# Context blocks requested three blocks ahead instead of two in a cross-attention layer

**Profiler page.** The page is one execution under the profiler, slowest core; times in us unless marked ns, Lnnn a source line. Parts: engine busy times, 40 slices in busy tenths (PEclk is TensorE's granted clock), DMA queues, the critical chain, the costliest instruction groups (busy, mean ns, idle before and its releaser), DMA issues.

```text
span 2218.3 us, 40235 instructions
## 1 busy us (share of the span) xinstructions
PE 2070.7 (93%) x15011; PEld 1582.7 (71%) x15011; DVE 1519.5 (68%) x1548; ACT 1071.1 (48%) x1266; POOL 135.7 (6%) x47
## 2 busy tenths in 40 slices
PE   6999999999999999999999999999999999993977
PEld 5777777777777777777777777777777777761965
DVE  5666676676666776666767667676766767677766
ACT  2444554555554555555555545555554545552540
POOL 5100000000000000000000000000000000003661
PEclk8999999999999999999999999999999999995978
DMA  5444443444334444344433444334433444354120
GB/s 164 110 105 104 117 102 87 120 104 109 105 96 116 104 107 105 93 120 104 104 104 96 121 104 101 104 97 123 104 96 104 102 123 103 94 164 154 77 76 10
DMA packets 111653, 234.74 MB, mean 106 GB/s; under 512 B 20065, under 2 KB 21761, under 8 KB 104321
## 3 DMA queue, kind: packets, MB, share of 16 engines
q1 hardware_dynamic: 111618, 234.29, 40.2%
HBM read 77.95 MB, written 0.54 MB: 35 GB/s over the span
## 4 chain that ended last, share of the span: by engine, by line
PE 57%; SPq 16%; DMA 11%; DVE 7%; ACT 6%; issue 3%; ACTq 0%; DVEq 0%
PE ps L567 19%; SPq L366 15%; PE ps L564 13%; PE ps L594 11%; DMA staging<-in_ctx 10%; PE ps L606 8%; ACT arena L899 4%; DVE k_split L1101 2%; ACT k_split L906 1%; PE ps L782 1%; PE ps L838 1%; DVE arena_r L1281 1%; PE ps L760 1%; DVE ctx_split L1095 1%; DMA arena<-in_wq 1%
## 5 line engine op out<-in xcount | busy, mean ns | idle before, releaser
L1116 DVE TENSOR_TENSOR arena<-arena 128x1024 f32<-128x1024 f32 x784 | 960.4, 1225 | 349.5 <-ACT arena L899 307.9
L899 ACT ACTIVATE arena<-ps 128x1024 f32<-128x1024 f32 x784 | 757.1, 1024 | 460.3 <-PE ps L594 379.8
L567 PE MATMUL ps<-ctx_split,w_split 128*128 128x512 f32 x2352 | 584.4, 398 | 0.0
L564 PE MATMUL ps<-w_split,ctx_split 128*128 128x512 f32 x2352 | 570.2, 391 | 0.0
L594 PEld LDWEIGHTS ps<-q_stack,k_stack 97*128 97x128 f32 x3136 | 412.1, 190 | 178.6 <-ACT arena L899 86.6
L594 PE MATMUL ps<-q_stack,k_stack 97*128 97x256 f32 x3136 | 476.2, 292 | 56.0 <-ACT arena L899 55.2
L567 PEld LDWEIGHTS ps<-ctx_split,w_split 128*128 128x128 f32 x2352 | 439.5, 193 | 84.8
L564 PEld LDWEIGHTS ps<-w_split,ctx_split 128*128 128x128 f32 x2352 | 428.5, 188 | 81.2
L606 PE MATMUL ps<-arena 128*32 128x256 f32 x6272 | 379.9, 382 | 0.0
L606 PEld LDWEIGHTS ps<-arena 128*32 128x32 f32 x6272 | 183.3, 109 | 169.4 <-issue 67.7
L906 ACT ACTIVATE k_split<-ps,small 128x512 fp32r<-128x512 f32 x196 | 135.0, 689 | 297.9 <-PE ps L567 297.9
(11 more groups left out here) (203 smaller groups left out, 624.5 us busy)
## 6 DMA issues: line engine op xcount, KB each, us to landing
k_stack<-k_split SPq DMA_DIRECT2D x1176, 128.0 KB, 2.4
staging<-in_ctx SPq DMA_DIRECT2D x49, 1024.0 KB, 4.8
wup<-in_wup SPq DMA_DIRECT2D x1, 4096.0 KB, 16.1
wgate<-in_wgate SPq DMA_DIRECT2D x1, 4096.0 KB, 14.2
wdown<-in_wdown SPq DMA_DIRECT2D x1, 4096.0 KB, 24.6
wup<-in_wproj SPq DMA_DIRECT2D x2, 2048.0 KB, 10.3
wgate<-in_wproj SPq DMA_DIRECT2D x1, 2048.0 KB, 8.0
oproj<-in_oproj SPq DMA_DIRECT2D x1, 2048.0 KB, 13.4
```

What stands on the lines that cost most here:

```text
L564: mm = pe.matmul(ps[:, bank, :], c_sb[:, b[1], s, c, n * P:(n + 1) * P], w_sb[:, 2 + w, c, :], start=(i == 0), stop=(i == len(terms) - 1))
L567: mm = pe.matmul(ps[:, bank, :], w_sb[:, w, c, n * P:(n + 1) * P], c_sb[:, b[1], s, c, :], start=(i == 0), stop=(i == len(terms) - 1))
L899: act.activation(probs[:, s % 4], ps[:, 2 * (s % 2):2 * (s % 2) + 2, :], ACT.Exp, scale=SCALE).then_inc(exp_done, 1)
L1116: v.tensor_tensor(acc[:, HG * g:HG * (g + 1), :], acc[:, HG * g:HG * (g + 1), :], probs[:, s % 4], ALU.add).then_inc(summed, 1)
```

**Timings so far.**

| what | value |
|---|---|
| time, median of 3 runs | 2219.5 us (2218.13 to 2221.45) |
| the profiled execution | 2219.89 us, span 2218.3 us |
| TensorE matmul busy | 2070.7 us, 93% of the span |
| VectorE, ScalarE busy | 1519.5 us (68%), 1071.1 us (48%) |
| mean granted TensorE clock | 0.97 of full |
| context loads in the loop | 47 from the block loop's line, 1 MB each |

**Reference program.**

```python
qh = _split_heads(q @ w_q.T + b_q)        # q: layernorm(x), 256 x 512
kh = _split_heads(k @ w_k.T + b_k)        # k = v = ctx_1024, 25088 x 512
vh = _split_heads(v @ w_v.T + b_v)        # 16 heads of 32
scores = jnp.einsum('bhqd,bhkd->bhqk', qh, kh) / jnp.sqrt(jnp.float32(d_k))
attn = jax.nn.softmax(scores, axis=-1)
out = jnp.einsum('bhqk,bhkd->bhqd', attn, vh)
...
return out @ w_o.T + b_o
```

**Patch.** The load is split off into a function of its own. Step b requests block b+3 and not b+2, and waits until block b+1, which held that half of `staging`, has been split. The block that no step requests any more, block 2, is requested once ahead of the loop. The rest of the order of SyncE's queue stays, and the last three steps are written out, since one fewer of them loads.

```diff
-                def move_block(b, first, last, load):
+                def load_context(b):
+
+                    sp.wait_ge(ctx_lo_done, CT * (r.count(b) - 1))
+                    sp.dma_start(staging[:, b[1]], ctx_rows(b)).then_inc(ctx_loaded[b[1]], 16)
+
+                def move_block(b, load):
                     if load:
-                        sp.wait_ge(ctx_lo_done, CT * (r.count(b) + 1))
-                        sp.dma_start(staging[:, b[1]], ctx_rows(after(b, 2))).then_inc(ctx_loaded[b[1]], 16)
-                    if not last:
-                        for two in range(G // 2):
-                            stack_keys(r, after(b), two)
-                over_blocks(sp, move_block)
+                        load_context(after(b, 3))
+                    for two in range(G // 2):
+                        stack_keys(r, after(b), two)
+
+                load_context((1, 0))
+                move_block((0, 0), True)
+                with sp.Fori(0, LOOPS - 1) as i:
+                    move_block((i, 1), True)
+                    move_block((i + 1, 0), True)
+                move_block((LOOPS - 1, 1), True)
+                move_block((LOOPS, 0), False)
+                move_block((LOOPS, 1), False)
```

**After the run.** The edit saved 4.1% of the run time.

The changed kernel takes 2127.55 us (median of 4 runs, 2126.67 to 2128.76) where the kernel before takes 2219.23 us in the same comparison: a ratio of 0.9586, 95% interval 0.9569 to 0.9603, or 91.7 us less. The span of the profiled execution falls from 2218.3 to 2126.4 us.

What follows compares the result with a forecast made beforehand. TensorE was taken to bound the block loop, except for one stretch per block; removing 46 waits x 1.94 us = 89 us gave 2130.5 us from 2219.5 us. Predicted 2131 us, range 2122 to 2149 us.

Steps and rivals of the forecast that it cites:

- The limit of the loop: TensorE's block loop: without waits one quarter of a block takes 9.46 us, so four take 37.84 us.
- The new wait of the load: SyncE's wait for the split of block b+1: ends in the last quarter of step b-1, where key stacking waits already.
- The sum: Whole block loop: 46 waits x 1.94 us = 89 us saved, from 2219.5 to 2130.5 us.
- The hidden part: ScalarE's wait for the context load, 4.36 us each: about 2.4 us hidden, 1.94 us not.
- The place of the stall: Where TensorE's surplus of 1.94 us per block was said to sit: in the first quarter.
- The reason given for why the load is covered: Context load: its data is used a whole step, some 38 us, later, so the 4.79 us landing is covered.
- The strongest way to fail: TensorE gets a lower clock without pauses, or a hidden wait replaces the old; within 0.2% 0.03, slower 0.01.
- hidden wait: V product on the context split, or scores on stacked keys, in each block; at 1.94 us time stays 2219.5 us.

**Why the forecast of 2131 us came out, and which of its steps did not.**

The cause of the 91.7 us: in the kernel before, the load of each context block was issued behind twelve key transfers and landed after ScalarE, which splits the block, wanted it; the exponentials queued behind that split held TensorE's next scores back. ScalarE waited 46 times, 4.36 us in the mean. With the change it waits never, and TensorE's step falls to 37.84 us. That it is the landing against ScalarE's need was shown by moving the load in SyncE's queue, with the lookahead of the change given back: put second among the last twelve key transfers of a step, the kernel took 2127.85 us, the same as the change; put behind all twelve it took 2199.1 us (one run). From there to the 2219.8 us of the kernel before, in the same comparison, it is another 20.7 us: in the kernel before, the branch of SyncE's loop stands ahead of every second load and makes its wait longer, and behind eight of these longer waits TensorE's clock fell.

- The limit of the loop, a dense chain of TensorE with four quarters of 9.46 us, was read rightly from the stretches without a wait, and it is what the kernel after runs at. The new wait of the load, for the split of an earlier block, cost nothing, as was forecast: no one waits for a load any more.
- The sum, 46 waits of 1.94 us each, gave 89 us; measured were 91.7 us. The size held, but its picture of one equal cost per step did not: 1.94 us came from one period of the trace. With the load behind eight of the twelve key transfers, ScalarE waited 3.81 us and a step was 1.14 us longer than 37.84 us, so 2.67 us of a wait cost nothing, and 46 x (4.36 - 2.67) = 78 us are plain waiting. Another 13 us are a lower clock, a term that the sum hadn't: eight of the 46 steps were 1.6 us longer, for example by a K product that took 4.50 us instead of 2.90 us, with a granted clock of 0.66 in that stretch. Together 91 us. That the period read, 39.78 us, was close to the mean of all 45, 39.79 us, is luck: steps without the lower clock took 39.1 to 39.3 us and 39.7 to 40.0 us, in turn.
- The hidden part was given as 2.4 us, from a mean wait and the surplus of one step. It is 2.67 us, and it is a threshold: with the load behind five of the twelve key transfers, ScalarE still waited 46 times, 1.23 us each, and the kernel took 2128.9 us, 0.9595 of the kernel before beside 0.9586 with the change.
- The place of the stall was named wrongly, as the first quarter of a step. ScalarE splits the first part of the context behind the first quarter's key rounding, so it is the scores and products of the second quarter that come late: in the timeline the step begins at 743.14 us and the gap is at 757.8 us. The intervals that the forecast compared were the right ones under a wrong name, so the sum didn't suffer.
- The reason given for why the load is covered, that its data is used a whole step later, is true of the change and far more than was needed: some 7 us of earlier issue, behind one of the twelve key transfers instead of all of them, bring the same time.
- The strongest way to fail, a lower clock once TensorE has no pauses, was the wrong way round. The granted clock went from 0.99 to 1.00 in the loop, because it was the pauses that lowered it: in the kernel before it fell only behind waits. With the load made later still, so that TensorE paused for 3.7 to 4.1 us in each step, the granted clock was 0.50 behind 45 of the 46 waits, the K products there took 4.29 to 4.48 us in all 46 steps, and the kernel took 2428 us. The Trainium skill's page "TensorE: Matmul & The Clock Gate", section "HAM oscillation — how this bites in real kernels", tells that matmuls which wait for a transfer in each turn of a loop can find the clock lowered each time; the trace of that later load agrees, in each of its 46 steps, while in the kernel before it was eight steps of 46. No hidden wait took the old one's place either: TensorE's waits of the scores for the exponentials fell from 55.2 us in 93 to 0.8 us in two (us in total, times, longest us; before, then after):

```profile
PE ps L594 <- ACT arena L899: 55.2, 93, 2.1
```

```profile
PE ps L605 <- ACT arena L910: 0.8, 2, 0.6
```

**What to carry to other kernels.**

Where a load lands too late, look first at what stands ahead of it in its queue: a transfer whose data has long been ready and whose buffer is free should not be issued behind transfers that wait for a late result. Read a stall's cost from the bounding engine's period, over all periods and not one, and not from the waiting engine's idle time: here the first 2.67 us of each wait were free. A wait of TensorE can cost twice, once as a pause and once as slow matmuls behind it, as in eight of the 46 steps here, so taking it away may bring more than its length.

**What the runs showed of the hardware.**

- The 1 MB load took 4.8 us to land when it was issued behind the last key transfer, but 6.4 to 7.1 us (medians) among the key transfers of 128 KB, issued every 0.64 us. The Trainium skill's page "DMA: Bandwidth & Descriptors", section "Queues, rings and completion order", has each copy of one issuing engine split over up to 16 rings, one on each of the same 16 DMA engines; that a copy issued among others lands later agrees with it.
- In the kernel before, the granted clock fell in some steps and not in others behind gaps of TensorE that look alike: 1.17 and 0.19 us ahead of a K product of 4.50 us, 1.26 and 0.18 us ahead of one of 2.90 us. In the whole trace, a first gap of 1.16 to 1.44 us came ahead of a slowed K product seven times and ahead of one at full speed 15 times. What decides between them stays open.
- The branch of SyncE's loop cost about 0.46 us in every second step of the kernel before (0.76 against 0.30 us from the last key transfer to the load). With the load still behind all twelve key transfers but ahead of the branch, the kernel took 2199.1 us against 2219.8 us in one run: 9 us are shorter waits, and the rest is the clock, since the K products behind the waits took 2.88 to 2.93 us in all 46 steps.
